# GpSimd normalises between its masks and clears the key tiles; values in pairs, logits in four parts, separate rows for the last batch

**Profile.** How to read it: one execution, slowest core, us unless ns; L and a number is a source line. 1 busy time by engine, 2 the same in 40 slices (tenths; PEclk the granted TensorE clock), 3 DMA queues, 4 the chain that set the end, 5 groups by cost and what they waited for, 6 DMA issues and landing times. The chain is left out here.

```text
span 2754.9 us, 46385 instructions
## 1 busy us (share of the span) xinstructions
PE 2469.7 (90%) x13728; PEld 1466.1 (53%) x13729; DVE 1283.5 (47%) x2618; ACT 946.0 (34%) x1474; POOL 633.9 (23%) x959
## 2 busy tenths in 40 slices
PE   4788998988998999898998999894699999999998
PEld 2444555555555555555555555553366666666665
DVE  5645656655565565555566456555122212122211
ACT  1243444343443443334344344441122222222222
POOL 0011211231132123113113212314322222222222
PEclk9799999799899889979989998996799999999999
DMA  3322223132133212313312223214222222222222
GB/s 123 85 71 80 52 72 110 42 104 93 41 89 108 65 50 92 114 41 97 101 40 86 89 78 104 59 59 170 56 45 45 44 45 44 45 45 44 44 45 32
DMA packets 122780, 196.18 MB, mean 71 GB/s; under 512 B 14400, under 2 KB 80576, under 8 KB 121824
## 3 DMA queue, kind: packets, MB, share of 16 engines
q1 hardware_dynamic: 94512, 158.92, 19.6%
q0 software_dynamic: 25776, 33.84, 7.3%
q10 hardware_dynamic: 2304, 1.05, 0.1%
HBM read 99.11 MB, written 94.64 MB: 70 GB/s over the span
## 5 line engine op out<-in xcount | busy, mean ns | idle before, releaser
L626 ACT ACTIVATE shared<-ring 128x1024 f32<-128x1024 f32 (+3 forms) x768 | 612.7, 810 | 911.6 <-PE ring L1196 724.1
L785 DVE TENSOR_REDUCE maxima<-ring 128x2 f32<-128x1024 f32 (+3 forms) x768 | 706.6, 952 | 401.4 <-PE ring L1183 281.8
L1183 PE MATMUL ring<-KT,QT 96*128 96x512 f32 (+3 forms) x1536 | 501.9, 424 | 105.7 <-DVE maxima L785 69.6
L531 POOL TENSOR_SCALAR_AFFINE_SELECT shared<-shared 128x256 f32<-128x256 f32 x512 | 208.3, 410 | 1404.6 <-ACT shared L626 1348.5
L1196 PE MATMUL ring<-QT,KT 100*128 100x512 f32 (+3 forms) x1536 | 497.5, 412 | 23.3 <-DVE maxima L785 8.3
L1482 PE MATMUL ring<-shared,xT 128*128 x1088 | 514.8, 596 | 1.2 <-DVE work L1439 0.7
L1234 PE MATMUL OB<-shared,V 128*32 128x256 f32 (+2 forms) x4864 | 418.6, 410 | 15.7 <-POOL shared L531 11.0
L1183 PEld LDWEIGHTS ring<-KT,QT 96*128 96x128 f32 x1536 | 267.9, 206 | 259.4 <-DVE maxima L785 141.9
L1383 POOL DMA_INDIRECT out<-rows x136 | 211.3, 1554 | 597.0 <-DVE rows L1446 575.9
L1196 PEld LDWEIGHTS ring<-QT,KT 100*128 100x128 f32 x1536 | 265.0, 208 | 121.8 <-issue 30.4
L1439 DVE TENSOR_TENSOR work<-work,ring 128x512 f32<-128x512 f32 x136 | 93.5, 687 | 475.0 <-PE ring L1482 475.0
(11 more groups left out here) (148 smaller groups left out, 1611.8 us busy)
## 6 DMA issues: line engine op xcount, KB each, us to landing
split_qk<-shared SPq DMA_DIRECT2D x96, 512.0 KB, 3.7
QT<-split_qk SPq DMA_DIRECT2D x64, 384.0 KB, 4.0
KT<-split_qk SPq DMA_DIRECT2D x128, 192.0 KB, 4.4
rows<-routed SPq DMA_DIRECT2D x136, 129.0 KB, 2.1
xin<-x SPq DMA_DIRECT2D x16, 512.0 KB, 4.5
shared<-x SPq DMA_DIRECT2D x8, 1024.0 KB, 6.6
out<-shared SPq DMA_DIRECT2D x8, 1024.0 KB, 6.3
shared<-gate_w SPq DMA_DIRECT2D x4, 1024.0 KB, 4.9
```

The source lines that it names most:

```text
L531: pool.affine_select(out=diagonal, in_=diagonal, compare_op=ALU.is_ge, fill=0.0, base=0, pattern=[[0, 2], [1, P]], channel_multiplier=-1). ...
L626: act.activation(probs[kt % 3][:, :, lo:hi], scores_pair(use.bank, hi - lo), ACT.Exp, scale=float(HD) ** -0.5).then_inc(s_act, 1)
L785: dve.tensor_reduce(maxima[:, :, qt, piece], scores, AX.X, ALU.max).then_inc(s_dve, 1)
L1183: last = pe.matmul(use.bank[:, j * 512:j * 512 + n], QT[par][0:ROWS, qt * P:(qt + 1) * P], KT[par][j][0:ROWS, lo:hi], start=True, stop=not ...
```

**Old kernel.**

| what | before |
|---|---|
| median of 3 runs | 2757.57 us (2751.3 to 2765.36) |
| the profiled execution | 2756.67 us, span 2754.9 us |
| mean granted TensorE clock | 0.928 |
| busy: TensorE, VectorE, ScalarE, GpSimd | 2469.7, 1283.5, 946.0, 633.9 us |
| 1110 to 1360 us: TensorE, VectorE, granted clock | 226.24 and 147.53 of 250 us, 0.90 |
| 1860 to 2060 us: TensorE busy, granted clock | 138.95 of 200 us, 0.82 |
| 2180 to 2755 us: TensorE busy, granted clock | 567.20 of 575 us, 1.00 |
| one normalised x tile, one expert row tile on VectorE (mean, 700 to 1650 us) | 446 ns, 406 ns |

**Computes.**

```python
x = L0_attn_x                                   # (8, 1024, 256)
n = layernorm(x)
q, k, v = split(n @ qkv_w + qkv_b)              # 16 heads of 16
att = softmax(where(causal, q @ k.T, -inf) / 4)
x = x + (att @ v) @ out_w + out_b
h = layernorm(x)
r = h * rsqrt(mean(h * h) + 1e-6) / sqrt(256) * router_scale
probs = softmax(r @ router_w)                   # 8 experts
w = probs of the best 2, over their sum, times per_expert_scale
x = x + sum over the best 2 of w * ((gelu(h @ g0) * (h @ g1)) @ linear)
```

**Change tried.**

- GpSimd instead of VectorE normalises the x tiles of the next batch (slots 1 and 3) and the expert rows of the batch before (slot 5), two tiles behind a mask.
- GpSimd instead of VectorE clears the key tiles at the start, with a semaphore of their own.
- Probabilities have four tiles instead of three; the products with the values are made at steps 1, 5, 9 and 11, two key tiles each, instead of one each at steps 0, 1, 3, 5, 7, 9, 10, 11.
- The router's logits are made in four pieces at steps 6 to 9 of slot 6 instead of in one at step 9.
- In the first stage all x tiles are turned, then all q and k pieces projected, then v; before, this went in two halves.
- The last batch's expert rows lie in a tile of their own (`last_rows`), so VectorE's wait for the lists comes at the placing of the rows instead of at their normalising. A Gelu activation of one column stands at the end of ScalarE's first block. The table of expert tiles is made in other buffers.

```diff
+        probs.append(work[:, 0:2])
         rows = [sb(f"rows{k}", [P, NT, ROW]) for k in range(TOP)]
+        last_rows = [work[:].rearrange("p a n -> p (a n)")[:, 0:NT * ROW].rearrange("p (t n) -> p t n", t=NT), rows[1]]
...
-        VALUES_AT = {0: 6, 1: 7, 3: 0, 5: 1, 7: 2, 9: 3, 10: 4, 11: 5}
+        VALUES_AT = {1: (6, 7), 5: (0, 1), 9: (2, 3), 11: (4, 5)}
...
-        ROUTER_AT, RANK_AT = (6, 9), (7, 8)
+        LOGITS_AT, RANK_AT = {(6, 6 + m): m for m in range(HALF)}, (7, 8)
...
-        first = [use for h in range(2) for use in (("xturn", 2 * h), ("xturn", 2 * h + 1), ("qk", 2 * h),
-                                                   ("qk", 2 * h + 1), ("v", 2 * h), ("v", 2 * h + 1))]
+        first = [(name, n) for name in ("xturn", "qk", "v") for n in range(HALF)]
...
+                for i in range(4):
+                    for j in range(2):
+                        link(pool.memset(KT[i][j][:].bitcast(F32), 0.0))
+                    link(pool.memset(KT[i][0][ROWS:ROWS + 2].bitcast(F32), 1.0))
+                    link(pool.memset(KT[i][1][ROWS:SCORED].bitcast(F32), 1.0))
+                    link(pool.memset(KT[i][1][ROWS:ROWS + 2].bitcast(F32), 0.0))
+                pool.sem_inc(s_keys, 1)
...
+                def normalise_x(b, t, turned):
+                    if t == 0:
+                        hold(s_link1, (b + 1) * FIRST_LINKS)
+                    if turned is not None:
+                        hold(s_filled, turned)
+                    pool.tensor_scalar(xn[:, t % 2], xin[:, t], norm1["moments"][:, t, 0:1],
+                                       norm1["rstd"][:, t:t + 1], ALU.subtract, ALU.mult).then_inc(s_xn, 1)
+
+                def normalise_rows(b, t):
+                    if t == 0:
+                        hold(s_link2, b * ROUTE_LINKS + NORMED_LINKS)
+                    pool.tensor_scalar(rows[0][:, t, 0:D], xres[:, t], norm2["moments"][:, t, 0:1],
+                                       norm2["rstd"][:, t:t + 1], ALU.subtract, ALU.mult).then_inc(s_h, 1)
...
+                        if s in (1, 3) and kt in (0, 2) and behind:
+                            for r in range(2):
+                                tile = (s - 1) * 2 + kt + r
+                                turned = None
+                                if tile >= HALF + 2 or tile in (2, 3):
+                                    turned = Use(b, flags, s, "xturn", tile // 2 - 1).filled
+                                elif tile >= HALF:
+                                    turned = Use(b, flags, 1, "xturn", 1).filled
+                                normalise_x(b + 1, tile, turned)
+                        if s == 5 and kt in (2, 3, 4, 5) and before:
+                            for r in range(2):
+                                normalise_rows(b - 1, 2 * (kt - 2) + r)
...
-                    values_before = kt - 3 if kt >= 3 else (-2, -1, -3)[kt]
-                    act.wait_ge(s_pv, 3 + g * NT + values_before + 1)
+                    act.wait_ge(s_pv, 4 + g * NT + kt - 3)
...
+                act.activation(first_gelu[:], ident[:, 0:1], ACT.Gelu_apprx_tanh)
...
-                for i in range(4):
-                    for j in range(2):
-                        link(dve.memset(KT[i][j][:].bitcast(F32), 0.0))
-                    link(dve.memset(KT[i][0][ROWS:ROWS + 2].bitcast(F32), 1.0))
-                    link(dve.memset(KT[i][1][ROWS:SCORED].bitcast(F32), 1.0))
-                    link(dve.memset(KT[i][1][ROWS:ROWS + 2].bitcast(F32), 0.0))
...
-                        if s in (1, 3) and u in (0, 1, 5, 6):
-                            t = (s - 1) * 2 + (0, 1, 5, 6).index(u)
-                            turned = None
-                            if t >= HALF + 2 or t in (2, 3):
-                                turned = Use(b, flags, s, "xturn", t // 2 - 1).filled
-                            elif t >= HALF:
-                                turned = Use(b, flags, 1, "xturn", 1).filled
-                            normalise_x(t, turned)
...
-                        if s == 5 and u >= 5:
-                            if u == 5:
-                                dve.wait_ge(s_listed, b)
-                                normalise_rows(0)
-                            normalise_rows(u - 4)
+                        if (s, u) == (5, 5):
+                            dve.wait_ge(s_listed, b)
...
-                dve.wait_ge(s_listed, B)
                 for t in range(NT):
-                    normalise_rows(t)
+                    normalise_rows(t, last_rows)
                 for i in range(NORM_STEPS):
...
-                    place(B - 1, k)
+                    if k == 0:
+                        dve.wait_ge(s_listed, B)
+                        dve.sem_inc(s_dve_passed, 1)
+                    place(B - 1, k, last_rows)
...
-                            if u in VALUES_AT:
-                                kt = VALUES_AT[u]
+                            for kt in VALUES_AT.get(u, ()):
```

More of the change, by code:

```diff
@@ L157, in preln_attention_then_routed_ffn @@
         zero_row = sb("zero_row", [P, ROW])
+        first_gelu = sb("first_gelu", [P, 1])
         tail_f = sb("tail_f", [P, E])
@@ L170, in preln_attention_then_routed_ffn @@
         s_wq = sem("weights_in"); s_wg = sem("gate_weights_in")
-        s_const = sem("constants_made"); s_dconst = sem("vector_constants")
+        s_const = sem("constants_made"); s_dconst = sem("vector_constants"); s_keys = sem("key_tiles_cleared")
         s_x = [sem(f"x_half_in{n}") for n in range(2)]; s_res = sem("residual_in"); s_resb = sem("residual_biased")
@@ L243, in slot_uses @@
                         uses.append((name, at(s, u)))
-                if (s, u) == ROUTER_AT:
-                    uses.append(("logits", 0))
+                if (s, u) in LOGITS_AT:
+                    uses.append(("logits", LOGITS_AT[s, u]))
                 if (s, u) == RANK_AT:
@@ L289, in preln_attention_then_routed_ffn @@
         final = [("o", 0)] + [(name, m) for name in ("aturn", "add", "hturn") for m in range(HALF)]
-        final += [("logits", 0), ("rank", 0)]
+        final += [("logits", m) for m in range(HALF)] + [("rank", 0)]
         FINAL, FINAL_COUNTS, _ = count_uses(
@@ L329, in preln_attention_then_routed_ffn @@
         NORM_STEPS = 2 + RSQRT_LINKS
+        FIRST_LINKS = NT + NT + 1 + RSQRT_LINKS
+        NORMED_LINKS = NT + NT + 1 + RSQRT_LINKS
         FIRST_STEPS = NT + 1 + RSQRT_LINKS
@@ L427, in _ @@
                     store_split(0, n)
-                sp.wait_ge(s_dconst, 1)
+                sp.wait_ge(s_keys, 1)
                 for n in range(2):
@@ L446, in _ @@
                 load_gates(0, 2, 4)
-                sp.wait_ge(s_pv, 3 + G * NT)
+                sp.wait_ge(s_pv, 4 + G * NT)
                 load_gates(1, 2, 4)
@@ L456, in _ @@
                 load_linear(2)
-                sp.wait_ge(s_dve, Use(B, None, None, "logits").taken)
+                sp.wait_ge(s_dve, Use(B, None, None, "logits", HALF - 1).taken)
                 load_gates(1, 4, 8)
@@ L508, in build_v, with scatter @@
                         .then_inc(s_v, 1)
-                def scatter(t, k):
+                def scatter(t, k, rows=rows):
                     pool.indirect_dma_start(
@@ L514, in scatter, with copy_rows @@
                         rows[k][:, t, :], None).then_inc(s_scat, 16)
-                def copy_rows(b, m):
+                def copy_rows(b, m, rows=rows):
                     if m == 0:
@@ L542, in slot @@
                                 hold(s_dve, Use(b, flags, 5, "v", 3).taken)
-                            hold(s_pv, 3 + g * NT)
+                            hold(s_pv, 4 + g * NT)
                             build_v(b1, s1, 1 - par)
@@ L580, in _ @@
                 for m in range(HALF):
-                    copy_rows(B - 1, m)
+                    copy_rows(B - 1, m, last_rows)
                 for k in range(TOP):
@@ L586, in _ @@
                     for t in range(NT):
-                        scatter(t, k)
+                        scatter(t, k, last_rows)
                 pool.wait_ge(s_scat, B * 16 * TOP * NT)
@@ L592, in _ @@
             def _(act):
-                act.sem_inc(s_pv, 3)
+                act.sem_inc(s_pv, 4)
                 act.sem_inc(s_o, 2)
@@ L622, in exps @@
                     lo, hi = exp_columns(u)
-                    values_before = kt - 3 if kt >= 3 else (-2, -1, -3)[kt]
-                    act.wait_ge(s_pv, 3 + g * NT + values_before + 1)
+                    act.wait_ge(s_pv, 4 + g * NT + kt - 3)
                     act.wait_ge(s_filled, use.filled)
-                    act.activation(probs[kt % 3][:, :, lo:hi], scores_pair(use.bank, hi - lo),
+                    act.activation(probs[kt % 4][:, :, lo:hi], scores_pair(use.bank, hi - lo),
                                    ACT.Exp, scale=float(HD) ** -0.5).then_inc(s_act, 1)
                 def copy_o(g, par):
-                    act.wait_ge(s_pv, 3 + (g + 1) * NT)
```

(76 more changed lines are left out.)

2 lines of the change are left out of this document (1 added, 1 removed).

**Effect.** The kernel needs nearly the same time, 0.4% less.

| | before | after |
|---|---|---|
| median | 2760.45 us (20 runs) | 2749.3 us (20 runs) |
| ratio after / before | | 0.996 (95% interval 0.9944 to 0.9976) |
| profiled execution, its span | 2756.67, 2754.9 us | 2748.89, 2747.1 us |
| first scores of batch 0 | 78.87 us | 59.23 us |
| first to last copy of a slot's output | 123.9 to 1869.4 us: 1745.5 us | 104.6 to 1873.7 us: 1769.1 us |

The change wins 11 us, a third of what its ends give. The four stretches up to the end add up in the two profiled executions: 19.3 us less up to the first copy of a slot's output, 23.6 us more from that copy to the last one, 12.7 us less in the last batch's routing, 0.6 us more in the experts (the last two from unrounded times); that is the 7.8 us between the spans.

What follows compares the result with a forecast made beforehand. TensorE bounds the kernel from 100 to 1860 us, waiting mostly for VectorE, and chains bound its two ends. Sum: 2757 - 23 (start) - 10 (end) - 7 (between) = 2717 us, range 2685 to 2743 us.

Steps and rivals of the forecast that it cites:

- Start: Before the first scores: clearing on GpSimd lets statistics start early, first turn about 15 us, q/k before v; about -23 us.
- the one it named: At the start: once statistics begin when x has landed, the weights become the next limit; first turn at about 15 us.
- End: Last expert rows: separate rows remove VectorE's 8.78 us wait for the lists, split logits overlap their copies; about -10 us.
- the split logits: At the end: logits in pieces overlap their copies by some 2 us, which the prediction only guessed.
- Between: Between the ends: fewer VectorE normalisations and looser mask waits, against bunched scores; -7 us net of 102 us of waits.
- where the maxima are late: In the batches: 16 normalisations a batch, some 0.43 us each, leave VectorE where TensorE waits for its maxima.
- loosens the mask waits: In the batches: fourth probability tile with later values eases TensorE's waits for GpSimd's masks, 10.7 us before.
- The rival that the prediction named: Bunched scores add 1 us of maxima waits in 56 slots, 56 against 33 us won; near 2780 us; slower 0.05.

Runs made afterwards that it cites:

- all three parts taken back: Changed kernel with values at eight separate steps, both normalisings on VectorE and the batches' logits whole; start, last batch's routing and fourth probability tile stay: 2739.8 us, ratio 0.9928.

**Why the prediction was wrong.**

The prediction was 2717 us (2685 to 2743), by 23 us less at the start, 10 less at the end and 7 less between. Measured were 2749.3 us, a ratio of 0.996 (0.9944 to 0.9976): a gain of 11 us where 40 were forecast, and a change within 0.5%, to which it gave a chance of 0.09.

**The main cause.** GpSimd's normalising of the expert rows, put between its masks, made TensorE wait for a mask once in every batch that has such rows, and the granted clock fell right behind it. In the changed kernel's trace this is one wait of 2.0 us in each of seven batches, where GpSimd has two row tiles of 1.22 us ahead of the mask. The clock fell to 1.2 GHz within 1.3 us of the end of each of the seven waits and stayed there for 10 to 14 us. With only those two row tiles moved from before that mask (the mask of key tile 5) to behind it, the kernel took 2733.1 us, 16 less, and in its trace TensorE stood at 1.2 GHz for no part of the seven slots in question (a slot is one pair of heads, taken from one output copy to the next), against 66.7 us in the changed kernel; with the expert rows back on VectorE 2724.1 us, 25 less; with the x tiles back on VectorE as well 2725.1 us, no further gain. In the changed kernel the stretch of batches took 1769.1 us against 1745.5 before, which gave back 23.6 of some 32 us that its two ends had won.

**Start: right in the main, somewhat too large.** It said that with the clearing on GpSimd the statistics start early, and forecast 23 us less; the first scores came 19.6 us earlier (59.23 against 78.87 us) and the first turn at 15.86 us where 15 was estimated. The estimate came near with another limit than the one it named: not the weights, for which no matmul of this stage waited, but VectorE's normalised tile. What was left out is that the later pieces wait for the staging buffers of the first (3.8 and 2.9 us on ScalarE), and that VectorE's normalising ran at 0.97 us a tile (median) beside GpSimd's clearing instead of 0.41.

**End: right.** It said that separate rows take away VectorE's wait for the lists, and forecast 10 us less. From the last slot's output copy to the first turn of expert rows it took 67.6 us against 80.4; the 8.78 us wait for the lists is gone. Whether the split logits gave the rest, as it guessed, was not tried.

**Between: wrong in sign, and this is the step that failed.** For the stretch of batches it took 7 us of gain, where the two traces show 23.6 us of loss. It said that moving 16 normalisations a batch off VectorE helps "where the maxima are late", and that the fourth tile with later values "loosens the mask waits". Three things in it did not hold.
- The cost on the receiving engine was never put in. A tile takes VectorE 0.41 to 0.45 us and GpSimd 1.22, and in each batch with expert rows two of them stand in GpSimd's queue right ahead of a mask that TensorE needs. The waits for masks grew from 10.7 to 22.0 us.
- The relief of VectorE was worth nothing that can be seen: expert rows on VectorE gave 2724.1 us, and the x tiles in addition 2725.1.
- Waits were taken at their length. Seven waits of 2 us are 14 us; the clock that falls behind them comes on top. In the profile of the kernel with two tiles moved, TensorE's busy time for the same 10,350 matmuls was 17.3 us less than in the changed kernel.

What it said of the fourth tile with later values was right where GpSimd had no tiles to normalise: with both normalisings on VectorE the waits for masks were 4.8 us against 10.7 before, and the kernel's 2725.1 us lie within the forecast range. With the fourth tile, but the values apart, they were 10.8 us.

**The rival that the prediction named was wrong too.** It said that bunched values make TensorE wait 56 us more for maxima, and the waits did grow by 48.5 us: 118.1 against 69.6. But with the values apart again the kernel took 2777.8 us, 28 more, while those waits fell to 59.7. And the kernels that took 2724 and 2725 us have 118.9 and 123.7 us of them. With bunched values TensorE's busy time in the batches is 1508 to 1540 us; with the values apart it is 1583 us before, 1589 with all three parts taken back and 1631 beside GpSimd's normalising. Bunching took 28 us off beside GpSimd's normalising, and together with the split logits 15 us beside VectorE's (2725.1 against 2739.8). That the waits grow because TensorE is through with its work sooner fits these numbers; no run shows it by itself. In the profiled executions the time at 1.2 GHz goes the same way: 409.6 us with the values apart against 314.0 in the changed kernel.

**Still open.** With values, logits and normalising all as before, and only the start, the end and the fourth probability tile changed, the kernel took 2739.8 us and not the 2728 that the two ends promise. What holds back these 11 us was not isolated; in its profile the stretch of batches is 15 us longer than before, with 20.5 us more at 1.2 GHz. Nor is it settled whether the logits in four pieces gain: whole, the kernel took 2757.2 us, with overlapping intervals.

**What to carry to other kernels.**

When work moves to another engine, price it there and look at what stands behind it in that engine's queue: here two tiles ahead of one mask cost 16 us, and moving them behind the mask gave these back. A total of waits ranks nothing by itself; the kernel with the most waits for maxima (123.7 us) was one of the two fastest, the one with the fewest (59.7) the slowest, and a single 2 us wait in each batch was the expensive one, since the clock fell behind it. Cut the two traces at the same events and add the stretches up first: here that showed a gain of 32 us and a loss of 24 where the medians showed a gain of 11.

**What the runs showed of the hardware.**

- GpSimd normalises a 128x256 tile in 1.22 us (minimum 1.21, maximum 1.23), three times VectorE's 0.41, although its bias addition on a tile of the same size takes 0.73 us.

```profile
L550 POOL TENSOR_SCALAR xn<-xin,n_moments,n_rstd x56: 1212/1224/1233, 100.9 to 1540.0; 128x256 f32<-128x256 f32 x56
```

- While GpSimd cleared key tiles, some of VectorE's operations were held up and others not. On 128x8 elements the shift and the scaling by constants took 0.90 and 0.98 us (0.17 before), the normalising of a 128x256 tile 0.97 us (median of eight; 0.41 before), and the tensor-tensor products right behind the scaling 0.17 us, beside a GpSimd memset that ran all the while (12.46 us in the timeline of the start). In the Trainium skill, page "SBUF — State Buffer", section "Who interferes with whom", stands that tensor_scalar can enter a mode that needs the port pair shared with GpSimd and then waits until a GpSimd instruction that was issued first has ended, while an operation with two SBUF inputs contends only with a GpSimd instruction that reads. The trace agrees: the memset reads nothing, and the 0.90 and 0.98 us are near the length of one memset (0.95).
- The granted clock went from 2.4 to 1.2 GHz behind a wait of 2 us amid dense work, seven times out of seven, and stayed there for 10 to 14 us. At one of them TensorE was busy 7.54 of the 8 us ahead of the window with the wait and 1.98 of the 4 us of that window, and the 8 us behind it (1140 to 1148) ran wholly at 1.2 GHz. In the kernel with two tiles moved, the clock stood at 1.00 through the same place (3.88 of 4 us busy) and at 0.94 in the 8 us behind it, in which TensorE was busy 6.70 us; it fell only at the end of those, and its mean over the next 8 us was 0.63.

```profile
1130.00:1134.00 4.00, 3.88 (x44) 2.13 (x34) 0.58 (x1) 2.23 (x5) 3.50 (x6) 1.00 0.01 4
1134.00:1142.00 8.00, 6.70 (x36) 3.70 (x37) 7.47 (x13) 3.83 (x5) 4.11 (x7) 0.94 0.42 122
1142.00:1150.00 8.00, 8.00 (x47) 5.05 (x46) 3.65 (x12) 2.75 (x4) 0.41 (x1) 0.63 0.34 109
```

In the Trainium skill, page "TensorE: Matmul & The Clock Gate", section "What's actually happening", stands that the clock follows how busy TensorE has been of late; these windows agree with that.
